# First layer of a graph network: one-hots of the targets on ScalarE, gates and types kept in PSUM

**Profiler page.** One profiled execution on the slowest core, in us unless ns is written; L12 is line 12 of the kernel. 1 busy time (PEld: TensorE's weight loads), 2 busy tenths in 40 slices (PEclk: granted clock), 3 DMA queues, 4 the chain that ended last, 5 costly groups with the idle time before them and its releaser, 6 DMA issues. The chain is left out here.

```text
span 9070.5 us, 164691 instructions
## 1 busy us (share of the span) xinstructions
PE 5244.2 (58%) x47508; PEld 4520.0 (50%) x47508; DVE 5167.9 (57%) x11305; ACT 2161.9 (24%) x5557; POOL 6335.7 (70%) x6478
## 2 busy tenths in 40 slices
PE   3666668888888888888657333333333333333332
PEld 3455557777767777777545333333333333333332
DVE  8766668888888888888697223223223223223223
ACT  0444444444444444444324000000000000000000
POOL 0677777777777777777600777777777777777775
PEclk9888878888888888888779555555555555555555
DMA  3433344454444454445433111111111111111111
GB/s 117 113 103 104 103 106 129 128 128 127 130 127 128 127 129 129 129 128 128 103 122 111 20 20 20 20 20 20 20 20 20 20 20 20 20 20 20 20 20 27
DMA packets 563846, 682.51 MB, mean 75 GB/s; under 512 B 198451, under 2 KB 425419, under 8 KB 562187
## 3 DMA queue, kind: packets, MB, share of 16 engines
q1 hardware_dynamic: 343147, 497.99, 20.9%
q0 software_dynamic: 206848, 162.58, 9.0%
q10 hardware_dynamic: 13728, 20.45, 0.6%
HBM read 565.14 MB, written 115.30 MB: 75 GB/s over the span
## 5 line engine op out<-in xcount | busy, mean ns | idle before, releaser
L801 POOL DMA_INDIRECT sorted_rows<-e_row,e_place x3232 | 3250.1, 1006 | 1244.1 <-issue 977.1
L2102 POOL DMA_INDIRECT e_rows_of<-h_rows,e_turn_row x3232 | 3056.7, 946 | 1329.7 <-issue 893.9
L2152 PE MATMUL e_ps_sum<-e_rows_of,e_same 128*128 128x48 f32 x6464 | 1462.0, 413 | 2600.2 <-DMA e_rows_of<-h_rows,e_turn_row 2600.2
L2152 PEld LDWEIGHTS e_ps_sum<-e_rows_of,e_same 128*128 128x128 f32 x6464 | 1408.8, 330 | 2653.4 <-issue 2653.4
L2175 DVE SCALAR_TENSOR_TENSOR agg<-e_ps_sum,in_first,agg 128x48 f32 x404 | 108.1, 268 | 2835.0 <-PE e_ps_sum L2152 2835.0
L2185 DVE TENSOR_SCALAR e_same<-e_ps_iota,low_all,norm_all 128x128 f32<-128x128 f32 x3232 | 1064.0, 402 | 0.0
L2132 ACT ACTIVATE e_turn_row<-row_all 128x8 int32 x400 | 83.4, 209 | 3920.7 <-DMA e_rows_of<-h_rows,e_turn_row 3920.7
L815 ACT ACTIVATE e_gated<-e_ps_gate,e_cw_adapt,cw_all 128x48 f32<-128x48 f32 x3232 | 956.9, 408 | 45.5 <-DVE e_cw_adapt L948 44.3
L824 ACT ACTIVATE e_type_row<-e_ps_z 119x1024 bf16<-119x1024 f32 x404 | 413.7, 1024 | 2078.6 <-PE e_ps_z L886 2074.4
L872 PE MATMUL e_ps_z<-e_is_high,z_table 104*128 104x512 bf16 x808 | 285.0, 439 | 778.7 <-DVE e_is_high L932 777.5
L917 PE MATMUL e_ps_emb<-e_back,e_in_node 128*128 128x49 f32 x5920 | 710.6, 275 | 0.0
(11 more groups left out here) (207 smaller groups left out, 7052.9 us busy)
## 6 DMA issues: line engine op xcount, KB each, us to landing
e_ids<-ids SPq DMA_DIRECT2D x808, 256.0 KB
e_back<-sorted_rows SPq DMA_DIRECT2D x296, 250.0 KB
e_attr<-in_attr SPq DMA_DIRECT2D x808, 80.0 KB
e_ids<-ids SPq DMA_DIRECT2D x404, 128.0 KB
sorted_rows<-e_row,e_place POOLq DMA_INDIRECT x3232
e_rows_of<-h_rows,e_turn_row POOLq DMA_INDIRECT x3232, 2.4
s_back<-sorted_rows SPq DMA_DIRECT2D x104, 250.0 KB, 2.6
e_window<-window_rows SPq DMA_DIRECT2D x404, 60.8 KB
```

The lines of the kernel that those rows point to most:

```text
L801: nc.gpsimd.indirect_dma_start(t["sorted_rows"], bass.IndirectOffsetOnAxis(ap=place[tt.u][:, k:k + 1], axis=0), row[:, tt.u, k, :], None). ...
L2102: nc.gpsimd.indirect_dma_start(rows_of[:, s, k, :], None, t["h2"], bass.IndirectOffsetOnAxis(ap=turn_row[s][:, k:k + 1], axis=0)).then_inc ...
L2152: last = pe.matmul(ps_sum[u % 2][:, 0:H], same[:, u % 2, k, :], rows_of[:, u, k, :], start=(k == 0), stop=(k == TILES - 1))
```

**Old kernel.**

- median of 3 runs: 9057.88 us (9051.76 to 9058.01)
- the profiled execution: 9072.27 us, span 9070.5 us
- busy over the span: PE / DVE / ACT / POOL: 58% / 57% / 24% / 70%
- POOL scatters of the first layer (L801): 3232, mean 1006 ns, first at 265.3 us, last at 4498.8 us

**Task.**

```python
def layer0(h, edge_index, edge_attr, distances, atom_z, node_mult, ...):
    src, dst = edge_index
    gate = silu(edge_attr @ W1.T + b1) @ W2.T + b2               # 40 -> 48 -> 48
    ei, ej = emb[atom_z[src]], emb[atom_z[dst]]                  # 119 types, 32 wide
    gate = gate + sum(ei * (ej @ adaptW.T), axis=-1, keepdims=True)
    cw = where(distances < 6, 0.5 * (cos(pi * distances / 6) + 1), 0)
    mj = node_mult[dst]
    msg = gate * h[dst] * (cw * mj)[:, None]
    agg = segment_sum(msg, src) / clip(segment_sum(mj, src), 1e-8)[:, None]
    return layernorm(h + agg) * gamma + beta
x = layernorm(x + layer0(x, ...))
x = layernorm(x + relu(segment_sum(relu_mlp(x)[src, rel] * norm, dst) + bias2))
```

**Modification.**

`is_high` and `in_window` are made on ScalarE in two passes each: `away = |own - id|`, then `relu(1 - away)`. The gates are written back into PSUM where they came from, and the message reads them there; the node weight, column H of the row, is copied by ScalarE on its own (`weight_ready`), and `gated` is gone. `is_type` compares the types directly in PSUM, and ScalarE's copy `type_row` is gone. TensorE's next gates now wait for the message.

```diff
@@ -692,14 +692,13 @@
         window = sb("window", [P, 2, WW], BF16)
         in_window = sb("in_window", [P, 2, GE], BF16)
         is_high = sb("is_high", [P, GE], BF16)
+        away = sb("away", [P, GE], BF16)
         z_masked = sb("z_masked", [P, GE], BF16)
-        type_row = sb("type_row", [Z, GE], BF16)
         is_type = sb("is_type", [Z, GE], BF16)
         of_dst = sb("of_dst", [P, 2, TILES, DW])
         emb_prod = sb("emb_prod", [P, TILES, G])
         adapt = sb("adapt", [P, TILES])
         cw_adapt = sb("cw_adapt", [P, TILES])
-        gated = sb("gated", [P, TILES, MW])
         in_block = sb("in_block", [P, TILES, BINS], BF16)
         own_rank = sb("own_rank", [P, TILES, BINS])
         running = sb("running", [P, BINS])
...
@@ -789,13 +789,14 @@
                 if tt.chunk is not None:
                     load_back(sp, tt)
 
-            sp.wait_ge(zeroed, 4)
+            sp.wait_ge(zeroed, 3)
             all_turns(sp, turn, lambda first: landed(sp, first))
 
         def scatters(pool):
             def turn(tt):
                 wait_in_loop(pool, c, place_ready, tt.g + 1)
                 wait_in_loop(pool, c, source_ready, tt.g + 1)
+                wait_in_loop(pool, c, weight_ready, tt.g + 1)
                 wait_in_loop(pool, c, msg_ready, tt.g + 1)
                 for k in range(TILES):
                     nc.gpsimd.indirect_dma_start(t["sorted_rows"], bass.IndirectOffsetOnAxis(ap=place[tt.u][:, k:k + 1], axis=0),
...
@@ -809,19 +810,33 @@
             def gate(g, s):
                 act.wait_ge(gates_ready, g + 1)
                 act.wait_ge(adapt_ready, g + 1)
-                if not isinstance(g, int) or g >= 1:
-                    act.wait_ge(msg_ready, g)
                 for k in range(TILES):
-                    last = act.activation(gated[:, k, 0:H], ps_gate[:, k * H:(k + 1) * H], ACT.Identity, bias=cw_adapt[:, k:k + 1],
+                    last = act.activation(ps_gate[:, k * H:(k + 1) * H], ps_gate[:, k * H:(k + 1) * H], ACT.Identity, bias=cw_adapt[:, k:k + 1],
                                           scale=c["cw_all"][:, bass.DynSlice(g, 1), k:k + 1].rearrange("p g k -> p (g k)"))
                 last.then_inc(gated_ready, 1)
 
+            def one_hot_of(ids, own, one_hot, n):
+                act.activation(away[0:one_hot.shape[0], :], ids, ACT.Abs, bias=own, scale=-1.0).then_inc(away_ready, 1)
+                act.wait_ge(away_ready, n + 1)
+                return act.activation(one_hot, away[0:one_hot.shape[0], :], ACT.Relu, bias=c["ones"][0:one_hot.shape[0], 0:1], scale=-1.0)
+
+            def high(g, s, uses2):
+                act.wait_ge(ids_in[s], uses2 * 48 + 48)
+                if not isinstance(g, int) or g >= 1:
+                    act.wait_ge(z_rows, g)
+                    act.wait_ge(window_ready, g)
+                one_hot_of(ids16[0:HIGH, s, 0, :], c["iota_pf"][0:HIGH, :], is_high[0:HIGH, :], g * 2).then_inc(high_ready, 1)
+
+            def window_of(g, s):
+                act.wait_ge(high_ready, g + 1)
+                if not isinstance(g, int) or g >= 2:
+                    act.wait_ge(rows_in_psum, g - 1)
+                one_hot_of(ids16[:, s, 1, :], c["window_node"][:, bass.DynSlice(g, 1)], in_window[:, s, :], g * 2 + 1).then_inc(window_ready, 1)
+
             def turn(tt):
                 g, s, u = tt.g, tt.s, tt.u
-                act.wait_ge(z_spread, g + 1)
-                if tt.after(1):
-                    act.wait_ge(type_ready, g)
-                act.activation(type_row[:], ps_z[0:Z, :], ACT.Copy).then_inc(type_row_ready, 1)
+                if not tt.last:
+                    high(g + 1, 1 - s, tt.next2)
                 if tt.after(1):
                     gate(g - 1, 1 - s)
                 act.wait_ge(pre_ready, g + 1)
...
@@ -835,8 +850,14 @@
                     act.wait_ge(scattered[u], tt.uses4 * (16 * TILES))
                 act.activation(row[:, u, :, MW], c["src_all"][:, bass.DynSlice(g, 1), :].rearrange("p g k -> p (g k)"),
                                ACT.Copy).then_inc(source_ready, 1)
-
-            act.wait_ge(zeroed, 4)
+                act.wait_ge(of_dst_ready, g + 1)
+                act.activation(row[:, u, :, H], of_dst[:, s, :, H], ACT.Copy).then_inc(weight_ready, 1)
+                if not tt.last:
+                    window_of(g + 1, 1 - s)
+
+            act.wait_ge(zeroed, 3)
+            high(0, 0, 0)
+            window_of(0, 0)
             all_turns(act, turn, lambda first: None)
             gate(NG - 1, 1)
 
...
@@ -848,7 +869,7 @@
             def gates(g, s):
                 wait_in_loop(pe, c, silu_ready, g + 1)
                 if not isinstance(g, int) or g >= 1:
-                    wait_in_loop(pe, c, gated_ready, g)
+                    wait_in_loop(pe, c, msg_ready, g)
                 for k in range(HALF):
                     last = pe.matmul(ps_gate[:, 0:TILES * H].rearrange("p (b k f) -> p b k f", b=2, k=HALF)[:, :, k, :],
                                      c["silu"][:, s, k * P:(k + 1) * P], c["w2b"][:], start=True, stop=True)
...
@@ -867,7 +888,7 @@
             def types(g):
                 wait_in_loop(pe, c, high_ready, g + 1)
                 if not isinstance(g, int) or g >= 1:
-                    wait_in_loop(pe, c, type_row_ready, g)
+                    wait_in_loop(pe, c, type_ready, g)
                 for b in range(2):
                     last = pe.matmul(ps_z[:, b * 512:(b + 1) * 512], c["z_table"][:], is_high[0:HIGH, b * 512:(b + 1) * 512],
                                      start=True, stop=True)
...
@@ -919,7 +940,7 @@
                 if not tt.last:
                     types(g + 1)
 
-            pe.wait_ge(zeroed, 4)
+            pe.wait_ge(zeroed, 3)
             types(0)
             all_turns(pe, turn, started_ranks)
             gates(NG - 1, 1)
...
@@ -927,14 +948,6 @@
             emb_of_src(NG - 1)
 
         def vector_all(v):
-            def high_and_window(g, s, uses2):
-                v.wait_ge(ids_in[s], uses2 * 48 + 48)
-                v.tensor_scalar(is_high[0:HIGH, :], ids16[0:HIGH, s, 0, :], c["iota_pf"][0:HIGH, :], None, ALU.is_equal).then_inc(high_ready, 1)
-                if not isinstance(g, int) or g >= 2:
-                    v.wait_ge(rows_in_psum, g - 1)
-                v.tensor_scalar(in_window[:, s, :], ids16[:, s, 1, :], c["window_node"][:, bass.DynSlice(g, 1)], None, ALU.is_equal)\
-                 .then_inc(window_ready, 1)
-
             def adapts(g, s):
                 v.wait_ge(emb_ready, g + 1)
                 v.wait_ge(of_dst_ready, g + 1)
...
@@ -952,7 +965,8 @@
                 v.wait_ge(gated_ready, g + 1)
                 if not isinstance(g, int) or g >= 4:
                     v.wait_ge(scattered[u], uses4 * (16 * TILES))
-                v.tensor_tensor(row[:, u, :, 0:MW], gated[:], of_dst[:, s, :, 0:MW], ALU.mult).then_inc(msg_ready, 1)
+                v.tensor_tensor(row[:, u, :, 0:H], of_dst[:, s, :, 0:H], ps_gate[:, 0:TILES * H].rearrange("p (t f) -> p t f", t=TILES),
+                                ALU.mult).then_inc(msg_ready, 1)
 
             def nodes_of(tt):
                 v.wait_ge(back_in[tt.u], tt.sums4 * 16 + 16)
...
@@ -986,8 +1000,10 @@
                     adapts(g - 1, 1 - s)
                 if tt.chunk is not None:
                     nodes_of(tt)
-                v.wait_ge(type_row_ready, g + 1)
-                v.tensor_scalar(is_type[:], type_row[:], c["iota_pf"][0:Z, :], None, ALU.is_equal).then_inc(type_ready, 1)
+                v.wait_ge(z_spread, g + 1)
+                if tt.after(1):
+                    v.wait_ge(emb_ready, g)
+                v.tensor_scalar(is_type[:], ps_z[0:Z, :], c["iota_pf"][0:Z, :], None, ALU.is_equal).then_inc(type_ready, 1)
 
                 v.wait_ge(block_ready, g + 1)
                 v.wait_ge(ranked, g + 1)
...
@@ -1005,18 +1021,14 @@
                  .then_inc(place_ready, 1)
                 if tt.after(1):
                     message(g - 1, 1 - s, (u - 1) % 4, tt.uses4 if u else tt.uses4 - 1)
-                if not tt.last:
-                    high_and_window(g + 1, 1 - s, tt.next2)
                 if tt.chunk is not None:
                     add(tt.n, tt.b, ps_sum).then_inc(added, 1)
 
             v.memset(attr[:], 0.0).then_inc(zeroed, 1)
-            v.memset(gated[:], 1.0).then_inc(zeroed, 1)
             v.tensor_copy(ps_iota_blocks, c["iota_rowf"][:, 0:BINS]).then_inc(zeroed, 1)
             v.tensor_copy(ps_iota, c["iota_rowf"][:]).then_inc(zeroed, 1)
-            v.wait_ge(zeroed, 4)
+            v.wait_ge(zeroed, 3)
             v.sem_inc(added, 4)
-            high_and_window(0, 0, 0)
             all_turns(v, turn, start_ranks)
             adapts(NG - 1, 1)
             message(NG - 1, 1, 3, NG // 4 - 1)
```

More of the change, by code:

```diff
@@ L727, in layer0_edges @@
         zeroed = sem("zeroed")
+        away_ready = sem("away_ready")
         high_ready = sem("high_ready")
@@ L732, in layer0_edges @@
         z_spread = sem("z_spread")
```

(2 more changed lines are left out.)

**Effect.** The kernel now needs 1.5% less time.

The changed kernel takes 8915.12 us (8913.81 to 8915.81, 4 runs) against 9056.54 us before (9051.76 to 9058.01): a ratio of 0.9846, 95% interval 0.9834 to 0.9858, or 141 us less. The profiled execution has a span of 8913.8 us. That of the kernel before took 9072.27 us, 14 us more than the slowest of these four runs, so what is read from its trace is rather too large.

The account below looks back on a forecast made before the run. GpSimd's scatters were taken to bound the first layer: scatters back at 0.957 to 0.962 us save 142 to 158 us, and perhaps 10 us comes back, so 9058 - 148 + 10 = 8920 us, range 8895 to 8980.

Parts of the forecast that it names:

- GpSimd sets the pace, and only the length of its scatters counts: First layer: GpSimd's scatters bound the time; back at 0.957 to 0.962 us each, they save 142 to 158 us.
- The 10 us that the prediction took back: First layer: a somewhat later start and a few scatters that still wait return perhaps 10 us of the saving.
- The comparisons from SBUF hinder it, passes on PSUM do not: Scatters overlapping VectorE's two bf16 comparisons take 1.50 us, plain ones 0.96; the type comparison from PSUM should leave GpSimd alone.
- The prediction's reading that a scatter that overlaps the two takes 1.50 us: First-layer scatter beside VectorE's two bf16 comparisons of 0.48 us each: 1.50 us instead of 0.96.
- ScalarE has room, about 8.5 us of 10.1: ScalarE per group: four passes of at most 1.02 us replace one copy, about 8.5 us, below GpSimd's 10.1.
- a loop through ScalarE, VectorE and TensorE: ScalarE's in-order one-hots delay other work; the loop takes about 10.8 us a group, 9180 us; chance of slower 0.07.
- VectorE loses 0.96 us of work and gains 0.55: VectorE per group: both target comparisons leave, 0.96 us; comparing types from fp32 PSUM input adds about 0.55 us.
- The gates in PSUM: Gates written back to PSUM and read there by VectorE's message; the prediction gave this no time of its own.

**Why the prediction was right.**

The main cause of the 141 us: two comparisons of 1024 columns from SBUF to SBUF, back to back on VectorE in every group, kept GpSimd's indirect DMAs waiting, and GpSimd sets the pace of the first layer. Two such comparisons, in the same form but computing nothing, put into the changed kernel brought it from a ratio of 0.9846 back to 0.997, 112 us, and the mean scatter from 958 to 996 ns. The remaining 28 us or so go with the comparison of the types: moved to PSUM alone, in the kernel before, it gave 9026.87 us, ratio 0.9969. That these 28 us are its own hindrance is not shown. In the trace before it held scatters for about 15 us over the layer, and with it moved the scatters took 70 us less while GpSimd was idle 45 us more.

- *GpSimd sets the pace, and only the length of its scatters counts.* Right. The scatter fell from 1006 to 958 ns, 3250.1 - 3097.5 = 152.6 us, where 142 to 158 had been worked out; the gap of 0.30 us stayed. The 10 us that the prediction took back for a later start and for scatters that still wait are not in the traces: the first start is only 2.2 us later (267.5 against 265.3 us), and from first to last the scatters' time shrank by 152.1 us. The spans of the two profiled executions differ by 156.7 us, and the medians by 141, because the profiled execution of the kernel before, 9072.27 us, lay 15.7 us above the median of its runs. That the 10 us brought the forecast, 8920 us, to within 5 us of the median is luck.
- *The comparisons from SBUF hinder it, passes on PSUM do not.* Right. With one more pass of 0.52 us per group on PSUM the changed kernel took 8911.44 us, with scatters of 959 ns. The prediction's reading that a scatter that overlaps the two takes 1.50 us was one row, and held for the pair; it would not hold for any pass of this kind. Put into the changed kernel, one lone comparison of 0.50 us from SBUF cost only 11.6 us in all, within the noise of the times (18 us by the scatters' sum), and two in a row of a constant table 32.5 us. Where a pass falls against the scatter decides: a lone pass added up to 0.26 us if it began some 0.1 us or more before the scatter, up to 0.10 us if it began 0.35 to 0.5 us after the scatter's start, and otherwise next to nothing.
- *ScalarE has room, about 8.5 us of 10.1.* Right in the sum, 8.4 of 10.1 us, wrong in the term: a pass of 1024 columns was to take at most 1.02 us and took 1.15. The waits between the passes were smaller than allowed for: the next pass starts 1.18 us after the last, where 1.02 us and an eighth of a microsecond of waits had been reckoned. The prediction feared most that a loop through ScalarE, VectorE and TensorE would become longer than GpSimd's group and give 9180 us. That ScalarE waits 1.3 us per group for row buffers shows that it did not.
- *VectorE loses 0.96 us of work and gains 0.55.* The step that was mis-sized. The comparison of the types, which now reads fp32 in PSUM, went from 490 to 1278 ns, 0.79 us more. VectorE's other pass of 1024 columns that reads the same PSUM tile stood in the trace before at 1280 ns:

```profile
L980 DVE SCALAR_TENSOR_TENSOR e_z_masked<-e_ids,iota_pf,e_ps_z 128x1024 bf16<-128x1024 uint8 x267 | 341.8, 1280 | 132.0 <-PE e_ps_z L872 130.5
...
L990 DVE TENSOR_SCALAR e_is_type<-e_type_row,iota_pf 119x1024 bf16<-119x1024 bf16 x267 | 130.9, 490 | 0.0
```

  VectorE's work per group hardly fell, from 8.63 to 8.57 us. It did no harm, since the pass left GpSimd alone. In the kernel before, where the one-hots were still VectorE's, the same step took all of VectorE's room and GpSimd waited 31.2 us for messages within 2800 us. So the move to ScalarE also paid for the slower comparison: with the one-hots back on VectorE the kernel took 9024.85 us, of the 111.7 us that GpSimd lost, 29.6 were idle.
- *The gates in PSUM.* Given no time of their own, and none shows: with the types and the gates in PSUM, but the pair still on VectorE, the ratio was 0.9969, and with the types alone 0.9969. VectorE had no room in either.

The Trainium skill, page "SBUF — State Buffer", section "SBUF: two separate sides", says that VectorE in a two-port mode and GpSimd contend for one pair of SBUF ports, that whoever starts first keeps it for the whole instruction, and that GpSimd's DMA descriptors wait meanwhile. The traces agree in kind: scatters next to `is_high` and `in_window` took up to 1.62 us instead of 0.96, and none beside ScalarE or PSUM passes did. They also show the other direction, VectorE waiting for GpSimd. Put alone into the changed kernel, the comparison from SBUF takes 0.48 us, but up to 0.72 when it starts 0.45 to 0.70 us after a scatter; the one from PSUM takes 0.52 us wherever it starts:

```profile
1995.18 0.96 POOL L803 DMA_INDIRECT sorted_rows<-e_row,e_place  x1 [0.30 <-issue]
1995.64 0.72 DVE L1025 TENSOR_SCALAR e_extra<-blk_all,iota_pf 128x1024 bf16<-128x1024 bf16 x1
```

"For the whole instruction" does not fit the scatter: comparisons that started up to 0.45 us after a scatter ran their full speed beside it, 0.48 us. The same page of the Trainium skill says that a pass with two SBUF inputs takes the pair only against a GpSimd instruction that reads SBUF. Here the message with both inputs in SBUF prolonged a wait, to 1.58 us, when it stood straight behind `is_high`; whether the scatter is such an instruction no run shows. At the head of the three passes the message adds nothing that can be seen: with the message from SBUF or from PSUM, scatters that start 0.10 to 0.15 us after it run 0.39 and 0.38 us longer alike. The pair behind it explains all of that, and would hide a shorter hold by the message.

**What to carry to other kernels.**

Where GpSimd issues indirect DMAs one after another and sets the pace, look at the longest of them in the timeline and at what VectorE does beside them: a median of 962 ns with a maximum of 1624 is such a hindrance, and its price is the mean less the median. Fast comparisons from SBUF to SBUF are worth moving even to an engine that needs five times as long for them (four passes of 1.15 us for two of 0.48), or to a slower form from PSUM, as long as that engine keeps room. Test a suspected hindrance with instructions of the very form in question; here a likeness of them, two comparisons of a constant table, showed 32.5 of 112 us.

**What the runs showed of the hardware that was not expected.**

- A scatter of 0.96 us seems to need VectorE's comparisons from SBUF out of the way at two moments. If a run of comparisons from SBUF began some 0.1 us or more before it, it is longer by the time from 0.13 us after its own start to the end of the run. With `is_high` pulled ahead of the message in the kernel before, the scatter at 2301.40 us was 0.62 us longer by this. With one lone comparison added to the changed kernel, the 40 scatters that it preceded by 0.1 to 0.2 us were 0.198 us longer in the mean, where this gives 0.195. If such a pass is running 0.84 us after the scatter's start, it is longer by the time from there to the run's end: the pair at 2288.53 to 2289.41 beside a scatter from 2288.53 made it 1.00 us, 0.04 over. In the trace of the changed kernel with two comparisons of a constant table:

```profile
2288.53 0.88 DVE L1026 TENSOR_SCALAR e_extra<-blk_all,iota_pf 128x1024 bf16<-128x1024 bf16 x2
2288.53 1.00 POOL L803 DMA_INDIRECT sorted_rows<-e_row,e_place  x1 [0.30 <-issue]
```

- Two passes of 0.48 us hold a scatter for 0.17 us or for 0.56 us at the same place in time, depending on the form of the instructions (both of a constant table on 128 partitions without semaphores, or the first on 104 partitions, the second with the group's own scalar, with waits and semaphores): 969 or 995 ns in the mean, 32.5 or some 113 us in the kernel. Which part of the form does it is open.
- ScalarE took 1148 ns for 1024 columns from SBUF whatever the type and the partitions (int16 or bf16, 104 or 128), against 1024 ns for the copy of 1024 fp32 columns from PSUM before.
